# Two row blocks of an expert taken chunk by chunk in the gate and up products

### What does this kernel compute?

```python
g = jax.nn.silu(jnp.einsum('td,edf->etf', x, w_gate)) * jnp.einsum('td,edf->etf', x, w_up)
expert_out = jnp.einsum('etf,efd->etd', g, w_down)     # D = 1024, F = 1408, E = 8
y = jnp.einsum('te,etd->td', combine, expert_out)
```

### What does the change do?

The loops over blocks and chunks change places on TensorE, ScalarE and VectorE: chunk cf of the first block is followed by chunk cf of the second, and the ring index k counts in that order. Both blocks' column counts are loaded before the chunks, each into a shape register of its own. The transposes of the next unit's rows, and their evictions, follow the second block's chunk. The wait of the down product for hT names the new last chunk of each block.

```diff
--- before.py
+++ after.py
@@ -1237,9 +1237,9 @@
 
 
             for u in range(NUNIT):
-                for blk in range(blocks_of(u)):
-                    for cf in range(NFM):
-                        k = blk * NFM + cf
+                for cf in range(NFM):
+                    for blk in range(blocks_of(u)):
+                        k = cf * blocks_of(u) + blk
                         v.wait_ge(act_done, M["act", "silu", u, k])
                         v.wait_ge(pe_done, M["pe", "up", u, k])
                         if k == 0:
@@ -1374,8 +1374,8 @@
                         s.activation(sg[k % 2][:, :], p_gu[k % 3][0], AF.Silu
                                      ).then_inc(act_done, 1)
 
-                        if blk == 0 and u + 1 < NUNIT and 3 <= cf and cf - 3 < tiles_of(u + 1):
-                            rows_T(s, C, u + 1, cf - 3)
+                    if u + 1 < NUNIT and 3 <= cf and cf - 3 < tiles_of(u + 1):
+                        rows_T(s, C, u + 1, cf - 3)
                 for t in range(tiles_of(u)):
                     a = tile0(u) + t
                     s.wait_ge(pe_done, M["pe", "dn", a, 1])
@@ -1618,8 +1618,8 @@
             one = t.alloc_register("one")
             t.reg_mov(one, 1)
             ncol = t.alloc_register("ncol")
-            sh_blk = t.shape_register(0)
-            sh_til = t.shape_register(1)
+            sh_blk = [t.shape_register(k) for k in range(2)]
+            sh_til = t.shape_register(2)
 
             def transposes(a, u, tt):
                 t.wait_ge(xg_in[a % XN], 16 * (a // XN + 1))
@@ -1652,9 +1652,11 @@
                 for blk in range(blocks_of(u)):
                     col = block0(u) + blk
                     t.reg_load(ncol, nblk[0:1, col:col + 1])
-                    t.move_shape([sh_blk], [[(one, ncol), (one, one), (one, one), (one, one)]])
-                    for cf in range(NFM):
-                        k = blk * NFM + cf
+                    t.move_shape([sh_blk[blk]],
+                                 [[(one, ncol), (one, one), (one, one), (one, one)]])
+                for cf in range(NFM):
+                    for blk in range(blocks_of(u)):
+                        k = cf * blocks_of(u) + blk
                         pb = p_gu[k % 3]
                         if k == 0:
                             t.wait_ge(wgu_in[b], 32 * (u // 2 + 1))
@@ -1670,14 +1672,14 @@
                             for c in range(NC8):
                                 x0 = c * 1024 + blk * 512
                                 mm = t.matmul(
-                                    pb[m].shape_from_register(sh_blk),
+                                    pb[m].shape_from_register(sh_blk[blk]),
                                     w[b][:, c * FE + cf * 128: c * FE + cf * 128 + 128],
-                                    xTu(u)[:, x0:x0 + 512].shape_from_register(sh_blk),
+                                    xTu(u)[:, x0:x0 + 512].shape_from_register(sh_blk[blk]),
                                     start=(c == 0), stop=(c == NC8 - 1))
                             C.up("gate" if m == 0 else "up", u, k)
                             mm.then_inc(pe_done, 1)
-                        if blk == 0 and u + 1 < NUNIT and 3 <= cf and cf - 3 < tiles_of(u + 1):
-                            transposes(tile0(u + 1) + cf - 3, u + 1, cf - 3)
+                    if u + 1 < NUNIT and 3 <= cf and cf - 3 < tiles_of(u + 1):
+                        transposes(tile0(u + 1) + cf - 3, u + 1, cf - 3)
                 M.at["pe", "gu", u] = C.n
                 t.wait_ge(wd_in, 16 * (u + 1))
                 for tt in range(tiles_of(u)):
@@ -1686,7 +1688,7 @@
                     t.move_shape([sh_til], [[(one, ncol), (one, one), (one, one), (one, one)]])
                     blk = tt // 4
                     if tt % 4 == 0:
-                        t.wait_ge(vec_done, M["vec", "h", u, blk * NFM + NFM - 1])
+                        t.wait_ge(vec_done, M["vec", "h", u, (NFM - 1) * blocks_of(u) + blk])
                     if tt == 0:
                         if u + 1 < NUNIT:
                             t.wait_ge(act_done, M["act", "xT",
```

### What did one profiled run look like?

One profiled execution on the slowest core, in us unless ns is written; L12 is line 12 of the kernel. 1 busy time (PEld: TensorE's weight loads), 2 busy tenths in 40 slices (PEclk: granted clock), 3 DMA queues, 4 the chain that ended last, 5 costly groups with the idle time before them and its releaser, 6 DMA issues.

```text
span 1867.2 us, 32867 instructions; the slowest of 8 cores (1827.3 to 1867.2 us)
## 1 busy us (share of the span) xinstructions
PE 1561.3 (84%) x11870; PEld 697.7 (37%) x11970; DVE 610.4 (33%) x1102; ACT 914.1 (49%) x1063; POOL 370.2 (20%) x317
## 2 busy tenths in 40 slices
PE   1456986879879999999999988989789898989853
PEld 1332322222223333333333344445444544544452
DVE  6643364455322212333221212222322222232243
ACT  2555884557767666666666133223232423333253
POOL 3550000000100000000300022323323232322443
PEclk9867997889989999999999998989798898989755
DMA  4559992110861211333217257999999999996646
GB/s 125 118 126 304 276 248 29 23 24 1 128 84 27 69 68 53 53 45 51 50 24 169 68 115 147 152 170 157 175 171 156 168 171 182 156 159 105 91 75 108
DMA packets 152667, 215.84 MB, mean 116 GB/s; under 512 B 21558, under 2 KB 115766, under 8 KB 150464
## 3 DMA queue, kind: packets, MB, share of 16 engines
q0 software_dynamic: 85632, 148.73, 50.4%
q1 hardware_dynamic: 58560, 63.97, 12.3%
q10 hardware_dynamic: 8320, 1.05, 0.4%
HBM read 270.04 MB, written 158.33 MB: 229 GB/s over the span
## 4 chain that ended last, share of the span: by engine, by line
PE 71%; DVE 11%; issue 5%; DMA 5%; ACT 5%; another core or an unknown queue 1%; POOL 1%; DVEq 0%; POOLq 0%; ACTq 0%; SPq 0%
PE p_f L1537 16%; PE p_sc L1672 14%; PE p_f L1566 8%; PE p_sc L1582 7%; PE p_f L1703 4%; PE p_sc L1703 4%; PE p_pv L1596 3%; DVE hT L1253 3%; DMA gring<-sw_up 2%; PE p_pv L1672 2%; PE p_sm L1672 2%; PE p_sm L1600 2%; PE p_f L1640 2%; ACT Pt L1347 2%
## 5 line engine op out<-in xcount | busy, mean ns | idle before, releaser
L1347 ACT ACTIVATE Pt<-p_sc,bias 128x1024 bf16<-128x1024 f32 x512 | 539.3, 1112 | 196.7 <-PE p_sc L1582 193.7
L1537 PE MATMUL p_f<-xnT,gring 128*128 128x512 bf16 x1408 | 350.1, 396 | 42.4 <-DVE accT L1006 18.4
L1582 PE MATMUL p_sc<-A,rk 32*128 32x512 bf16 x1024 | 203.8, 395 | 27.5 <-ACT Pt L1347 25.1
L1672 PE MATMUL p_sc<-xT,wG 128*128 128x0 bf16 x1216 | 165.8, 267 | 54.7 <-DVE hT L1253 24.1
L1537 PEld LDWEIGHTS p_f<-xnT,gring 128*128 128x128 bf16 x1408 | 128.7, 100 | 220.5 <-issue 99.7
L1253 DVE TENSOR_TENSOR hT<-sg,p_sc 128x512 bf16<-128x512 bf16 x152 | 104.5, 688 | 249.6 <-PE p_sc L1672 208.2
L563 POOL DMA_INDIRECT out<-y,idxS x80 | 125.3, 1566 | 282.5 <-ACT y L1385 135.0
L1566 PE MATMUL p_f<-Dw,hS 128*128 128x512 bf16 x704 | 166.5, 384 | 0.0
L1672 PE MATMUL p_sc<-xT,wU 128*128 128x0 bf16 x1216 | 155.4, 259 | 4.8 <-issue 4.7
L1394 ACT ACTIVATE xT<-p_f 128x1024 bf16<-128x1024 bf16 x80 | 81.5, 1023 | 158.1 <-PE p_f L1640 141.3
L409 POOL DMA_DIRECT2D gring<-sw_gate x22 | 19.7, 894 | 644.0 <-PE p_sc L1582 527.8
(11 more groups left out here) (268 smaller groups left out, 1561.0 us busy)
## 6 DMA issues: line engine op xcount, KB each, us to landing
wG<-w_gate POOLq DMA_DIRECT2D x8, 2816.0 KB
wU<-w_up POOLq DMA_DIRECT2D x8, 2816.0 KB
wD<-w_down POOLq DMA_DIRECT2D x8, 2816.0 KB
gring<-sw_gate POOLq DMA_DIRECT2D x22, 512.0 KB, 6.9
gring<-sw_up POOLq DMA_DIRECT2D x22, 512.0 KB, 8.6
kept_g<-zeros SPq DMA_DIRECT2D x4, 2816.0 KB, 22.4
kept_u<-zeros SPq DMA_DIRECT2D x4, 2816.0 KB, 27.4
kept_d<-zeros SPq DMA_DIRECT2D x4, 2816.0 KB, 31.7
```

The costliest lines, as they stand in the source:

```text
L1347: s.activation(Pt[k % 4][:, :], p_sc[:, pr * 1024:(pr + 1) * 1024], AF.Exp, scale=0.125, bias=bias[:]).then_inc(act_done, 1)
L1537: mm = t.matmul(p_f[m][:, :], gring[k % 3][:, w0:w0 + 128], xnT[:, kc * T + tg * 512: kc * T + tg * 512 + 512], start=(kc == 0), stop=(kc ...
L1582: mm = t.matmul(p_sc[:, j * 512:(j + 1) * 512], rk4[32 * j:32 * j + 32, kc * 128:(kc + 1) * 128], A[qb][32 * j:32 * j + 32, gq * 512:(gq + ...
L1672: mm = t.matmul(pb[m].shape_from_register(sh_blk), w[b][:, c * FE + cf * 128: c * FE + cf * 128 + 128], xTu(u)[:, x0:x0 + 512].shape_from_ ...
```

### What were the times without the change?

| | before |
|---|---|
| median of 3 runs | 1869.91 us (1867.18 to 1900.39) |
| profiled execution: time; span of its slowest core | 1868.95 us; 1867.2 us |
| span of the cores of die 0; die 1 (median) | 1863.4 us; 1831.6 us |
| TensorE busy in the span; mean granted clock, core 3 | 84%; 0.892 |
| SiLU (line 1374), mean of one | 597 ns |
| product hT (line 1253), mean of one | 688 ns |
| eviction of transposed rows (line 1394), mean of one | 1023 ns |

### What happened to the run time?

Faster: a run takes 1.0% less time than it did.

| | before | changed |
|---|---|---|
| median of the paired runs | 1875.21 us (20 runs) | 1855.42 us (20 runs) |
| ratio, changed to before | | 0.9896, 95% interval 0.9869 to 0.9923 |
| profiled execution: time; span of its slowest core | 1868.95 us; 1867.2 us | 1897.64 us; 1895.9 us |

The change makes the kernel 1.0% faster, about 20 us; 1825 us were forecast. Ratios leave out runs in which some cores had a lowered clock, medians don't, and the profiled execution of the changed kernel is such a run (cores 4 and 5 in the whole expert stage, cores 2 and 3 from about 1500 us on), so lengths in its expert stage are read on core 2 before 1500 us and on cores 0, 1, 6 and 7.

A forecast was written before the change was run, and what follows sets the result against it. It took TensorE's waits in the narrow chunks, mostly from the ring of three banks, as the limit: 6.5 us for each of eight experts, 52 us, less some 7 us for late weights, leaves 45 us: 1825 us, range 1804 to 1851 us.

The forecast's parts named there:

- weights that now come just late: Expert stage: weight loads, unchanged while TensorE gets faster, were to take back some 7 us of the 52 us gain.
- The waits in the narrow stretch: Eleven narrow chunks after eleven wide ones, gate and up: waits, mostly for hT, hidden; 7.7 to 8.4 us off two experts.
- The down tile behind the narrow stretch: First down tile after the narrow chunks, 7.52 us against 4.91 us for a later pair: up to 2.6 us removed.
- The last eviction of transposed rows: Last transposes now come just before the down tiles, so their eviction lies open: a new wait of about 1 us.
- The sum of these: Net gain in the expert stage before the weights' share: 6.5 us for each of eight experts, 52 us.
- strongest counter-case: Weight loads have almost no slack, TensorE waits for weights: only 20 us remain, 1850 us; chance of within 2%: 0.37.
- the DMA share: Expert stage: already 0.99, with weight loads unchanged; cited beside the 7 us that late weights should take back.

### Why was the prediction wrong?

The forecast was 1825 us, a gain of 45 us; measured was a gain of 1.0%, about 20 us. It had right what TensorE would gain, and its failing step was one term: that weights which now come just late would take back some 7 us.

- The waits in the narrow stretch: forecast to vanish, and they did. Gate and up of an expert fell from 53.5 to 47.8 us on four cores, and one expert's 48.1 us are busy throughout.
- The down tile behind the narrow stretch took 7.5 us, and in the next expert the granted clock of that stretch was 0.69, a mix of the two levels, 1.2 and 2.4 GHz. The tile now takes 4.9 us, and the clock is 0.95 to 0.98 in both stages of two experts. This was in the forecast as up to 2.6 us.
- The last eviction of transposed rows, which now lies open ahead of the down products, was forecast at about 1 us an expert and is a wait of 1.26 us in seven of eight. Moving the transposes a chunk earlier took that wait away and no time with it: the time was 0.9972 of the kernel before, the change itself 0.9896.
- The sum of these was put at 52 us. With the gate and up loads cut to an eighth from the third expert on, so that the DMA queue has pauses, the change takes 0.9707 where the kernel before takes 1.0015: 3.1% of 1875 us, 58 us, give or take 13. The traces of these two kernels give 5.5 us an expert, 44 us for eight. That term was sized about right.
- The DMA queue, forecast to take back 7 us, took some 38 us (58 less 20; 24 to 52 with the intervals). This is the main cause of the small gain. One GpSimd queue carries the weight loads and the scatters, the indirect DMAs that add the results y to the output, in the order of issue, and in the period looked at, 81 us, it had no pause. The kernel before was already about at the queue's pace: its period was 82.0 us on four cores, and cutting its loads to an eighth changed nothing (1.0015). The change brought TensorE's own period to 76.0 us (measured with light loads), and the queue then set the pace, 81.8 us. An eighth less of those loads, 25 us of queue time in all, gave 22 us.
- The forecast did name this as its strongest counter-case, at 1850 us, and that is nearly the time that came; it was given too little weight. Neither its 7 us nor the 20 us of the counter-case was worked out from a row, so that the second came close to the measured gain is in part luck. The row that should have decided was the DMA share, 0.99 to 1.06 through an expert: a queue that is busy all the time can give back at most the difference between the old period and its own. That was 0.2 us an expert here (82.0 to 81.8 us, a mean of cores that gained between -0.9 and 1.3 us), where 45 us ask for 5.6. The trace before shows no wait of TensorE for gate or up weights; that says that they weren't late, not that the queue had slack.
- How the queue makes itself felt was not foreseen: as waits for y, not for weights. A scatter issued behind the weights lands 19 us later, and with four y buffers the fifth tile waits for it. These waits are a symptom: with eight buffers most of them vanish, TensorE waits 27 us for the up weights, and the time is 0.9935.

Where the remaining gain lies: on cores 0, 1, 6 and 7 the eight experts together are 14 us shorter, 6.6 us in the first, 1.2 us in the second to the sixth, 6.4 us in the last two. In the first expert the full gain was there; its down products took 25.6 us, where the later ones with their waits for y took 30.6. In the eighth the DMA share was 0.56 to 0.69 on these cores, so the queue had pauses. What makes 20 us of these 14 is open. So is what limits the queue: no run here tells its own engines from the memory behind them.

### What carries over to other kernels?

A stage like this one, in which TensorE has gaps and the DMA queue has none, may be bound by both: before a gap is closed, ask what period the queue alone needs, and cap the gain by it. A kernel that doesn't speed up when its loads are cut may still have a queue without slack; here the same cut behind the change was what told. Results that went out on the queue which brings the weights waited behind them, so a wait for an output buffer can mean that the queue is full of input.

### What did the runs show that was not expected?

- The queue had no slack to give and yet cost nothing before: with 7/8 of the gate and up loads of six experts gone the kernel before ran at 1.0015 of itself.
- One and the same shortage showed up as waits for y (26.7 us on core 2 of the changed kernel) or for weights (27.3 us on core 7 with eight y buffers), depending on how many buffers y had.
- Closing the narrow stretch also removed a stretch of low clock: 0.69 in the narrow stretch before, and in another expert a first down tile 2.6 us longer than a later one; with narrow chunks between wide ones the first down tile takes what the later one takes, 4.91 us.
